# Graph, mixer and MoE block on one core: last mixed chunk written in place, loads regrouped, bias added by VectorE, head products reordered

## The edit

The sixth mixed chunk is written by VectorE straight into `f0_hi[:, 5]` and `f0_lo[:, 5]`, and only chunks 0 to 4 are loaded back. GpSimd issues that load in its head loop at `j = 10`, ahead of the sixth chunk's factors, and waits for the sixth chunk's last product before it. The projection bias goes ahead of the expert biases and of `qk_b`, and these wait for the six projection weights to be split. The sum `xr + pj_b` moves from GpSimd to VectorE. In the attention, `v3` goes ahead of four head products in a row, and `mT` of tiles 2, 3 and 4 moves up a step.

```diff
--- before.py
+++ after.py
@@ -226,13 +226,17 @@
     f_step("v", 1)
     f_step("v", 2)
     x_step("wT")
-    for hp in range(MH // 2):
-        if hp >= 2 and hp + 1 < KC:
-            f_step("v", hp + 1)
+    f_step("v", 3)
+    for hp in range(4):
         x_step("av", hp)
-        if hp >= 3:
-            x_step("mT", hp - 3)
-    h_steps("w2", {(0, 2): lambda: x_step("mT", 3), (0, 5): lambda: x_step("mT", 4)})
+    f_step("v", 4)
+    x_step("av", 4)
+    for t in range(2):
+        x_step("mT", t)
+    f_step("v", 5)
+    x_step("mT", 2)
+    x_step("av", 5)
+    h_steps("w2", {(0, 0): lambda: x_step("mT", 3), (0, 4): lambda: x_step("mT", 4)})
     mark("gate")
     return steps, slot[0], psum, before_sums
 
@@ -249,6 +253,7 @@
 STEPS, MOE0, PSUM, BEFORE_SUMS = plan()
 assert MOE0 % RING == 0
 MOE_USES = [PSUM.uses[2 * p] for p in range(3)]
+PROJ_PIECES = next(s[3] for s in STEPS if s[1] == "proj") + 6
 AGG_AT = [i for i, s in enumerate(STEPS) if s[1] == "agg"]
 FIRST_MIX = next(i for i, s in enumerate(STEPS) if s[1] == "mzT")
 
@@ -258,7 +263,7 @@
              ("wo", 0, 0, 1): (8,), ("wo", 0, 0, 3): (9,), ("agg", 5): (10,), ("wo", 0, 1, 2): (11,)}
 AS_ROW_AT = {1: (7,), 2: (8, 9), 4: (10, 11)}
 MIX_AT = {1: 3, 4: 4, 10: 5}
-Y_AT = {1: 3, 6: 4, 11: 5}
+Y_AT = {1: 3, 6: 4}
 
 
 def softmax_schedule():
@@ -504,7 +509,7 @@
                                                    sem("p_used"))
         rden_ready, agg_freed = sem("rden_ready"), sem("agg_freed")
         mix_rr, y_ready, y_stored = sem("mix_rr"), sem("y_ready"), sem("y_stored")
-        y_loaded, xr_loaded, xr_ready = sem("y_loaded"), sem("xr_loaded"), sem("xr_ready")
+        y_loaded, xr_loaded, e_blk_set = sem("y_loaded"), sem("xr_loaded"), sem("e_blk_set")
         late_loaded = sem("late_loaded")
         sc_sub, sc_exp, eblk_ready = sem("sc_sub"), sem("sc_exp"), sem("eblk_ready")
         o_stored = [sem("o_stored0"), sem("o_stored1")]
@@ -785,6 +790,12 @@
             for j in range(NHD):
                 if j + 2 < NHD:
                     load_rows(j + 2)
+                if MIX_AT.get(j) == KC - 1:
+                    wait_filled(pool, ("mix", KC - 1, 2))
+                    pool.wait_ge(y_stored, 32 * (KC - 1))
+                    for i, t in enumerate((f0_hi, f0_lo)):
+                        pool.dma_start(t[:, 0:KC - 1, :].bitcast(F32), y_scr[i, 0:128 * (KC - 1), :].rearrange("(k p) n -> p k n", p=128)
+                                       ).then_inc(y_loaded, 16)
                 if j in MIX_AT:
                     mix_factors(MIX_AT[j])
                 for nxt in AS_ROW_AT.get(j, ()):
@@ -796,25 +807,18 @@
                 if j in Y_AT:
                     store_y(Y_AT[j])
 
-            wait_filled(pool, ("mix", KC - 1, 2))
-            pool.wait_ge(y_stored, 32 * KC)
-            for i, t in enumerate((f0_hi, f0_lo)):
-                pool.dma_start(t[:, :, :].bitcast(F32), y_scr[i].rearrange("(k p) n -> p k n", p=128)).then_inc(y_loaded, 16)
-
             pool.wait_ge(agg_freed, NHD)
             pool.wait_ge(p_used, NT * NHD)
             wait_filled(pool, ("gT", L - 1, 1, 2))
             for p0, p1 in ((0, 112), (112, 125)):
                 pool.dma_start(xr[p0:p1], a["x"].rearrange("(t p) n -> p t n", p=TT)[p0:p1]).then_inc(xr_loaded, 16)
             pool.wait_ge(relu_split, KC * (L + 2))
+            pool.dma_start(pj_b[:, :], a["L0_mix_b_proj"].rearrange("(a n) -> a n", a=1).to_broadcast([TT, D])).then_inc(xr_loaded, 16)
+            pool.memset(e_blk[:, :, :], 0.0).then_inc(e_blk_set, 1)
+            pool.wait_ge(w_lo_ready, PROJ_PIECES)
             pool.dma_start(fcb_row[:, :, :], a["L0_ffn_fc_b"].rearrange("(h e) (k p) -> (e k) h p", p=128, h=2)).then_inc(eb_loaded, 16)
             pool.dma_start(pb_row[:, :], a["L0_ffn_proj_b"].rearrange("e (k p) -> (e k) p", p=128)).then_inc(eb_loaded, 16)
-            pool.dma_start(pj_b[:, :], a["L0_mix_b_proj"].rearrange("(a n) -> a n", a=1).to_broadcast([TT, D])).then_inc(xr_loaded, 16)
             pool.dma_start(qk_b[:, :], a["L0_ffn_W1_b"][0:2 * D].rearrange("(a n) -> a n", a=1).to_broadcast([TT, 2 * D])).then_inc(late_loaded, 16)
-            pool.wait_ge(xr_loaded, 48)
-            for t in range(NT):
-                pool.tensor_tensor(xr[:, t, :], xr[:, t, :], pj_b[:, :], ALU.add).then_inc(xr_ready, 1)
-            pool.memset(e_blk[:, :, :], 0.0).then_inc(xr_ready, 1)
             for t in range(NT):
                 rstd_of(NT + t)
 
@@ -937,6 +941,7 @@
                         pe.wait_ge(relu_split, KC * (args[0] + 3))
                 elif args == (0, 0):
                     pe.wait_ge(y_loaded, 32)
+                    pe.wait_ge(y_ready, KC)
 
             def pivot_sums(i):
 
@@ -1348,7 +1353,7 @@
                 elif name == "scores":
 
                     act.wait_ge(sc_sub, 2)
-                    act.wait_ge(xr_ready, NT + 1)
+                    act.wait_ge(e_blk_set, 1)
                     for s in range(2):
                         r = slice(64 * s, 64 * s + 64)
                         act.activation(e_blk[r, :, r], w_t[r, :, r], ACT.Exp, scale=1.0 / float(N) ** 0.5).then_inc(sc_exp, 1)
@@ -1707,10 +1712,11 @@
                                                             op0=ALU.mult, op1=ALU.mult))
                         wait_freed(dve, job)
                         chain.link(dve.tensor_tensor(t_fm[:, :], t_fm[:, :], k_fm[:, :], ALU.mult))
-                        if f:
+                        if 0 < f < KC - 1:
                             dve.wait_ge(y_stored, 32 * f)
-                        chain.link(dve.tensor_copy(y_hi[:, :], t_fm[:, :]))
-                        dve.tensor_tensor(y_lo[:, :], t_fm[:, :], y_hi[:, :].bitcast(F32), ALU.subtract).then_inc(y_ready, 1)
+                        hi, lo = (y_hi[:, :], y_lo[:, :]) if f < KC - 1 else (f0_hi[:, f, :], f0_lo[:, f, :])
+                        chain.link(dve.tensor_copy(hi, t_fm[:, :]))
+                        dve.tensor_tensor(lo, t_fm[:, :], hi.bitcast(F32), ALU.subtract).then_inc(y_ready, 1)
                 elif name == "agg":
                     j = args[0]
                     dve.wait_ge(p_used, NT * (j + 1))
@@ -1727,7 +1733,9 @@
                 elif name == "proj":
                     g, t = args
                     c = slice(384 * g, 384 * g + 384)
-                    dve.wait_ge(xr_ready, t + 1)
+                    if g == 0:
+                        dve.wait_ge(xr_loaded, 48)
+                        chain.link(dve.tensor_tensor(xr[:, t, :], xr[:, t, :], pj_b[:, :], ALU.add))
                     wait_freed(dve, ("wo", L - 1, g, t))
                     chain.link(dve.scalar_tensor_tensor(out=x2[:, t, c], in0=gacc[:, t, c], scalar=0.0, in1=xr[:, t, c],
                                                         op0=ALU.max, op1=ALU.add))
```

## The program it belongs to

```python
# one block on 625 nodes x 768 features, float32
xn = layernorm(x)
x  = x + gnn(xn) + mix(xn)            # gnn: three GAT layers on xn @ W_ah, 4 heads each, then relu(cat @ W_out + b_out)
x  = x + ffn(layernorm(x))

# mix: 12 heads of 64 columns; columns are l2-normalised over the nodes
q, k, v = split(xn @ w_qkv);  q, k = l2(q), l2(k)
D_inv = 1 / (N + q * sum_k)           # per column
y     = v * k * (q * k * D_inv)       # elementwise in effect, after transposes
mix   = y @ w_proj + b_proj

# ffn: attention over the head columns, then a mixture of experts
w   = softmax(Q^T K / sqrt(N));  o = w @ V      # per head, 64x64 scores
a   = o.reshape(N, D) @ W2 + b2
x   = global_layernorm(a + x);  m = top-2-of-8 experts(x);  return global_layernorm(m + x)
```

## Baseline

| | before |
|---|---|
| median of three runs | 1294.93 us |
| the profiled execution: its time / its span | 1291.49 us / 1289.7 us |
| busy share TensorE / VectorE / ScalarE / GpSimd | 93% / 59% / 38% / 13% |
| shares of the chain that ended last: TensorE / VectorE / DMA / ScalarE | 74% / 12% / 4% / 4% |
| the last part of mixed chunk 5 on TensorE, from the chain | 525.30 us, for 5.24 us |
| load of a projection weight on the chain | 551.93 us, for 19.61 us |
| what the DMA engines moved at 537 to 549 / 549 to 571 / 571 to 577 us | 277 / 261 / 111 GB/s |
| granted TensorE clock at 549 to 571 / 571 to 577 / 577 to 592 / 592 to 614 us | 1.00 / 0.80 / 0.85 / 1.00 |

### One profiled run, no edit

One profiled execution on the slowest core, in us unless ns is written; L12 is line 12 of the kernel. 1 busy time (PEld: TensorE's weight loads), 2 busy tenths in 40 slices (PEclk: granted clock), 3 DMA queues, 4 the chain that ended last, 5 costly groups with the idle time before them and its releaser, 6 DMA issues.

```text
span 1289.7 us, 20262 instructions
## 1 busy us (share of the span) xinstructions
PE 1196.3 (93%) x7793; PEld 1156.6 (90%) x7793; DVE 761.5 (59%) x1665; ACT 492.3 (38%) x761; POOL 170.7 (13%) x233
## 2 busy tenths in 40 slices
PE   4899889996899899989999979999999999999997
PEld 3777778986899899989999879999999999999997
DVE  6789975777678655546623357732672366226753
ACT  3332213345665645413203226611661266126500
POOL 3012223433211210230200101010000000000000
PEclk9899989998899999999999989999999999999998
DMA  7132343647423431481323425232223222232211
GB/s 181 50 87 78 108 103 87 175 152 173 121 70 98 131 77 53 152 222 38 93 55 116 151 62 136 74 86 75 64 72 86 74 74 74 74 87 68 68 38 60
DMA packets 143021, 123.90 MB, mean 96 GB/s; under 512 B 12308, under 2 KB 133272, under 8 KB 142930
## 3 DMA queue, kind: packets, MB, share of 16 engines
q1 hardware_dynamic: 125980, 79.60, 21.7%
q0 software_dynamic: 16624, 42.68, 12.1%
q10 hardware_dynamic: 326, 0.37, 0.1%
HBM read 108.92 MB, written 13.57 MB: 95 GB/s over the span
## 4 chain that ended last, share of the span: by engine, by line
PE 74%; DVE 12%; DMA 4%; ACT 4%; issue 3%; POOL 2%; DVEq 1%; ACTq 0%; POOLq 0%
PE ps L893 49%; PE ps L904 15%; PE ps L987 6%; DMA w_raw<-in_L_mix_w_proj_dram 2%; DVE w_lo L1442 1%; DVE oh_s L1565 1%; DVE junk L1526 1%; DVE prob L1507 1%; DVE oh_d L1566 1%; PE ps L1021 1%; DMA as_row<-as_scr 1%; DVE prob L1516 1%; PE ps L916 1%; DMA a_bc<-in_L_gnn_a_dst_dram 1%; DVE junk L1689 1%
## 5 line engine op out<-in xcount | busy, mean ns | idle before, releaser
L893 PE MATMUL ps<-f_hi,w_hi 128*128 128x314 f32 x1008 | 247.6, 316 | 17.6 <-DVE w_lo L1824 5.7
L893 PE MATMUL ps<-f_lo,w_hi 128*128 128x314 f32 x1008 | 243.0, 311 | 0.0
L893 PE MATMUL ps<-f_hi,w_lo 128*128 128x314 f32 x1008 | 242.9, 311 | 0.0
L1442 DVE TENSOR_TENSOR w_lo<-w_raw,w_hi 128x768 fp32r<-128x768 f32 x185 | 178.2, 989 | 36.8 <-ACT w_hi L1204 36.0
L904 PE MATMUL ps<-w_hi,f_hi 128*125 128x384 f32 x540 | 188.9, 350 | 7.2 <-DVE w_lo L1442 5.1
L893 PEld LDWEIGHTS ps<-f_hi,w_hi 128*128 128x128 f32 x1008 | 175.7, 193 | 21.6 <-issue 16.1
L904 PE MATMUL ps<-w_lo,f_hi 128*125 128x384 f32 x540 | 184.8, 342 | 0.0
L904 PE MATMUL ps<-w_hi,f_lo 128*125 128x384 f32 x540 | 184.6, 342 | 0.0
L893 PEld LDWEIGHTS ps<-f_lo,w_hi 128*128 128x128 f32 x1008 | 175.4, 193 | 0.0
L893 PEld LDWEIGHTS ps<-f_hi,w_lo 128*128 128x128 f32 x1008 | 174.5, 192 | 0.0
L1395 ACT ACTIVATE w_hi<-w_raw 128x768 fp32r<-128x768 f32 x90 | 73.6, 841 | 168.0 <-PE ps L893 167.8
(11 more groups left out here) (250 smaller groups left out, 1563.6 us busy)
## 6 DMA issues: line engine op xcount, KB each, us to landing
w_raw<-in_L_ffn_proj_w_dram SPq DMA_DIRECT2D x48, 384.0 KB, 3.4
w_raw<-in_L_ffn_fc_w_dram SPq DMA_DIRECT2D x47, 384.0 KB, 3.6
w_raw<-in_L_ffn_W_w_dram SPq DMA_DIRECT2D x24, 384.0 KB, 3.8
rows<-mz_scr POOLq DMA_DIRECT2D x24, 312.5 KB, 5.0
w_raw<-in_L_gnn_W_dram SPq DMA_DIRECT2D x18, 384.0 KB, 4.5
w_raw<-in_L_mix_w_qkv_dram SPq DMA_DIRECT2D x18, 384.0 KB, 5.3
w_raw<-in_L_gnn_W_out_dram SPq DMA_DIRECT2D x18, 384.0 KB, 4.5
h_scr<-h_st POOLq DMA_DIRECT2D x30, 188.5 KB, 5.3
```

Of the source, the lines that this page charges most:

```text
L893: ins = pe.matmul(ps[:, b + o:b + o + HT], w, x[:, k, c0:c0 + HT], start=(k == 0 and i == 0), stop=(k == nk - 1 and i == 2))
L1442: return dve.tensor_tensor(w_lo[:, n_slot, :], w_raw[:, n_raw, :], w_hi[:, n_slot, :].bitcast(F32), ALU.subtract)
```

## On the chip

Run time stayed within half a per cent, down by 0.32%.

The changed kernel takes 1289.6 us, the median of 20 runs (1286.13 to 1293.02), against 1294.34 us before (20 runs, 1289.82 to 1298.73). The ratio is 0.9968, 95% interval 0.9957 to 0.9979: 4.1 us less, with 2.7 to 5.6 us possible (the two medians differ by 4.7 us). The profiled execution took 1291.04 us with a span of 1289.2 us. That is only 0.5 us less than the profiled execution of before, so the two single spans do not show the result; the stages have to be compared one by one.

The account below looks back on a forecast made before the run. The prediction took TensorE to bound the kernel between 520 and 770 us, its few waits being what can be won. Terms -5.1 + 4.5 + 1.5 - 2.5 gave about -2 us: 1293 us, range 1285 to 1301.

Parts of the forecast that it names:

- The projection's wait goes: TensorE's 5.1 us wait for weights before the projection's second column half was to go: minus 5.1 us.
- A new wait comes: GpSimd's late factors delay VectorE's sixth mixed chunk, so remainders for the output product's second half come later: plus 4.5 us.
- The clock dip cancels: The clock dip behind the old projection wait probably moves to the new wait and cancels, with no term in the sum.
- The bias on VectorE: Bias sums cost VectorE about 1 us per tile for five tiles, mostly inside its waits: plus 1 to 2 us.
- The attention: Earlier merged-tile transposes shorten TensorE's waits, while four head products in a row delay tile 1: minus 2.5 us in all.
- its own items: In the attention: tile 4's 2.1 us hidden, half the other 2.1 hidden, 1.1 before head products closed, tile 1 2 late.
- The 1303 us named for the other side: Strongest opposite case: new wait keeps its dip, VectorE falls behind by five sums, attention gains nothing; slower given 0.12.

## Review

### Why the prediction was right, and where its steps missed

The forecast was 1293 us, a gain of about 2 us put together from four terms (-5.1 + 4.5 + 1.5 - 2.5, or -1.6 us). 1289.6 us was measured, 4.1 us less than before, in the range and in the forecast direction. The range of 1285 to 1301 us is wide beside such a gain, so the hit alone says little, and the terms fared differently.

**The projection's wait goes: held.** The forecast gave 5.1 us for the end of TensorE's wait for the weights of the projection's second half. It is gone in each of the four executions with the new loads; the weights' loads land in 4.5 us at the median instead of 14.0.

**A new wait comes: held in size, by another path.** The forecast said that GpSimd would compute the last mixed chunk's factors only behind the wait for the chunk's last product and two load issues, and that VectorE would start near 535.1 us; it started at 535.07 us. The Trainium skill, "PSUM — Partial Sum Buffer", section "Engine vs sequencer instructions", has GpSimd's queue as strictly first in, first out, and the trace agrees: the factors stood 2.0 us behind the end of that product. The forecast then put plus 4.5 us on TensorE's wait for VectorE's remainders, which the second half of the GAT output product needs and which already cost 0.9 us. TensorE stopped earlier instead, for 4.2 us, at the PSUM bank that VectorE's first operation frees, and the 0.9 us wait vanished. The second half still began 12.2 us behind the chunk's last product instead of 7.2, in each of the three executions with this order on GpSimd: plus 5.0 us, near the forecast.

**The clock dip cancels: this step failed.** A clock dip is a stretch at a lower granted clock behind a wait; the forecast let the one behind the old wait move to the new one and cancel. Behind the old wait 72 products took 15.17 us instead of 12.6 at the spacing of 0.175 us, so 2.6 us were lost, and they are won back. Behind the new one the granted clock was 0.66 from 536 to 541 us, and 11 products came at about 0.32 us each, which is 1.6 us more than at full speed. But this is already inside the 5.0 us, and nearly all of it took the place of a wait: the last remainder was made at 542.13 us and the second half began at 542.39 us, so at full speed TensorE would have waited for the remainders and gained only some 0.2 us, an estimate from these two times. So the old dip left and the new one cost almost nothing. The stretch from the last mixed chunk to the projection's end agrees: -5.1 - 2.6 + 5.0 = -2.7 us, and it went from 60.90 to 58.22 us. The Trainium skill, "TensorE: Matmul & The Clock Gate", section "What's actually happening", has only two levels, 1.2 and 2.4 GHz; the spacing of 0.32 us beside 0.175 agrees with it, and 0.66 is then a mean over both.

**The bias on VectorE: oversized.** Forecast at plus 1 to 2 us. The stage from the first transpose behind the projection to the first value product went from 87.78 to 87.96 us, and was 87.95 us in three more executions of it: plus 0.2 us.

**The attention: oversized, and on a wrong account.** The forecast was minus 2.5 us (its own items, 2.1, half of 2.1 and 1.1 won and 2 lost, add to 2.25), with merged tile 1 about 2 us late. Tile 1's transpose waited 4.0 us, and 3.3 and 2.9 us in two more executions; on its chain in the changed kernel two stores of head products, one behind the other, took 3.6 us each to land, where the median before was 2.8. With a new 1.3 us for value products and 0.5 left for transposed tiles, the waits of this part add to 5.8, 5.1 and 4.7 us, against 5.3 before: as waits, the reordering won next to nothing. What paid was not priced: the old order's two 2.1 us waits are each followed by a clock dip of 1.5 us in two of three executions; in the new order only the 4.0 us wait had one, also of 1.5 us. The stretch from the first value product to the end of `w2` was 79.2, 82.2 and 82.2 us in the old order, and 81.4, 79.2 and 78.9 us in the new one: minus 1.4 us in the means.

So the total came out larger than forecast because misses of opposite sign were unequal: the dip gave 2.6 us more and the bias 1.3 us more, the new wait 0.5 us less and the attention 1.1 us less, which brings -1.6 to -3.9 us. The 1303 us named for the other side is not reached by its own terms: -5.1 + 4.5 + 5 and a dip of 2.6 us make about 1302.

**The main cause.** The regrouped loads end TensorE's 5.1 us wait for projection weights with the clock dip behind it, and net of the new wait they take 2.9 us out of the stretch from the last mixed chunk to the projection's end: 61.1 us is the mean of four executions with the old loads (60.7 to 61.6), 58.2 us of three with the new ones and the factors behind the load. That difference is far outside its scatter and is shown. With the attention's 1.4 us and the bias it makes 2.9 + 1.4 - 0.2 = 4.1 us, beside 2.7 to 5.6 us measured. Timed apart, the loads and the bias gave 0.8 us less (3.1 less to 1.6 more) and the attention's order 0.3 us more (1.9 less to 2.5 more). Both intervals hold what the stages give, near one end; as medians the two parts add to 0.5 us less and do not show the gain. The attention's share rests on three executions each, which overlap, and stays open in size. Which part of the regrouping ended the wait for the weights, the earlier and smaller load of the mixed chunks or the bias rows put behind the weights, was not run apart and stays open.

**What kept it small.** With the last chunk's factors issued ahead of the load, and all else as changed, the kernel took 1285.5 us (ratio to before 0.9943, 0.9922 to 0.9965) and the stretch to the projection's end 53.6 us; the second half of the GAT output product then began 7.4 us behind the last mixed chunk instead of 12.2. So the change gives back 4.65 us of what its loads win by placing 2.8 us of small work behind a wait and two load issues. In time that is about 3 us, and its interval overlaps a little with that of the changed kernel. With the head products one by one and the merged tiles still moved up, it took 1287.6 us (0.9949, 0.9929 to 0.9969), which is not clear of the changed kernel's 0.9957 to 0.9979.

### What to carry to other kernels

A load that is issued earlier on an engine that computes, too, holds back whatever stands behind it in that engine's program: move the small work that others wait for ahead of the load's wait, not behind it. When an engine starts late, look at all that waits for it and price the delay at the last of these: here TensorE stopped 4.2 us at a PSUM bank, then ran slowly, and no longer waited 0.9 us for the remainders, and only the start of the products that need the remainders, 5.0 us later, gave the cost. When a wait goes, count the slow products behind it too; here they were 2.6 us beside 5.1. And when a change is worth a few microseconds and the executions scatter by ten, cut the traces at common points and compare stages, in more than one execution.

### What the runs showed of the hardware that was not expected

A TensorE wait of 2.1 us was followed by a lower granted clock in some executions of the same order and not in others: 54 products took 8.08 us at a clock of 1.00 in one, and 9.58, 9.58 and 9.62 us at 0.82 in three. A short wait thus had two prices here, 2.1 us and 3.6 us.

The stretch ahead of the end of the last mixed chunk, whose instructions are the same in all versions but for the place of GpSimd's work near its end, took 525.4 to 533.2 us in eight executions. This spread of 7.8 us is larger than the whole effect, and its cause stays open. It is not why the first two profiled spans differ by only 0.5 us: there the stretch took 530.5 and 530.2 us, the 2.7 us won up to the projection's end were nearly lost again in the attention, with 79.2 us before, without a dip, and 81.4 us after, with one.
